# A gated attention and mixture-of-experts layer: GpSimd splits its weight slice ahead of a wait, and the next expert pair's rows are gathered in the middle of the current pair

### What does this kernel compute?

```python
x = x + tanh(g_xattn[0]) * xattn(layernorm(x), ctx_512, ctx_512)   # x: 64 x 128 x 512
x = x + tanh(g_ffn[0]) * ffn(layernorm(x), Wr, Wg, Wu, Wd, Wsg, Wsu, Wsd, Wse)

# xattn: 32 query heads on 8 key/value heads, head size 16, softmax over 128 context rows
# ffn, over all 8192 tokens at once:
probs = softmax(x @ Wr)                       # 32 experts
topw, topi = top_k(probs, 4); topw = topw / sum(topw)
shared = silu(x @ Wsg) * (x @ Wsu) @ Wsd      # 1408 wide
shared = shared * sigmoid(x @ Wse)
# every expert takes the first 64 tokens that chose it (CAP = 64)
xe = zeros(32, 64, 512).at[sel, posc].add(x[tok] * valid)
g = silu(einsum('ech,ehf->ecf', xe, Wg)); u = einsum('ech,ehf->ecf', xe, Wu)   # 352 wide
ye = einsum('ecf,efh->ech', g * u, Wd)
out = shared.at[tok].add(ye[sel, posc] * (w * valid))
```

### Which lines change?

In the first scope, GpSimd's part of the weight split moves ahead of the block that waits for `top_done` (VectorE's mask of the chosen experts). In the second scope, `expert` no longer gathers its own `xe` rows at its start: a new function `gather_x(p + 1)` is called within `expert(p)`, behind its first gather into `eo`, and waits until pair `p`'s rows were transposed and its selection weights computed. The intermediate `y1` moves from `xe` to a buffer shared with `eh` and `ehT`, so ScalarE waits for the sums of the pair before (`eo_done`) before it writes `eh`. VectorE's wait for `eof_set` moves behind its first split and `route_start`.

```diff
--- before.py
+++ after.py
@@ -377,6 +377,10 @@
                         inverse_root(B + 2, stat1, mv1, ve1, rs1, qraw_done, rs1_done)
                     if (B - 2).ok:
                         inverse_root(B - 2, stat2, mv2, ve2, rs2, xn_done, rs2_done)
+                    if weights_split(B):
+                        pool.wait_ge(whi_done, B.pair + 1)
+                        alone(pool, spare_p)
+                        nc.gpsimd.tensor_tensor(w_cols(wgu_l, B.pair), wst_cols, w_cols(wgu_h, B.pair).bitcast(F32), ALU.subtract).then_inc(wlo_done, 1)
                     b = B - 4
                     if b.ok:
 
@@ -394,10 +398,6 @@
                         alone(pool, spare_p)
                         nc.gpsimd.tensor_tensor(chosen[:, bass.ts(b.n, 1), :].rearrange("p a e -> p (a e)"), one_sum[:, :],
                                                 key_of[:, bass.ts(b.n, 1)].to_broadcast([128, NE]), ALU.mult)
-                    if weights_split(B):
-                        pool.wait_ge(whi_done, B.pair + 1)
-                        alone(pool, spare_p)
-                        nc.gpsimd.tensor_tensor(w_cols(wgu_l, B.pair), wst_cols, w_cols(wgu_h, B.pair).bitcast(F32), ALU.subtract).then_inc(wlo_done, 1)
 
                 chain.per_turn = 2 * (1 + 1 + 1 + 1 + 1)
                 iterations(pool, body, chain)
@@ -722,8 +722,10 @@
             hh = [sb(f"hh{i}", [128, TILE], F32R) for i in range(2)]
             hl = [sb(f"hl{i}", [128, TILE], F32R) for i in range(2)]
             xe = sb("xe", [128, ROW])
-            eh = sb("eh", [128, FE])
-            ehT = sb("ehT", [128, 3, 128])
+            ebuf = sb("ebuf", [128, FE + 3 * 128])
+            eh = ebuf[:, 0:FE]
+            ehT = ebuf[:, FE:FE + 3 * 128].rearrange("p (c t) -> p c t", c=3)
+            y1 = ebuf[0:CAP, 0:E]
             eo = sb("eo", [CAP, E])
             cur_idx = sb("cur_idx", [128, 1], U32)
             cur_tok = [sb(f"cur_tok{h}", [CAP, 1], U32) for h in range(2)]
@@ -737,7 +739,6 @@
             edn = ew[:, 0:2 * 3 * E].rearrange("p (h c n) -> p h c n", h=2, c=3)
             xraw = chosen[:, :, :].rearrange("p b e -> p (b e)").rearrange("p (k t) -> p k t", k=KC)
             xeT = top[:, :, :].rearrange("p a n -> p (a n)").rearrange("p (k t) -> p k t", k=KC)
-            y1 = xe[0:CAP, 0:E]
 
 
             zeros = xe[0:1, :]
@@ -785,6 +786,7 @@
             esilu_done, eh_done, ehT_mm, ehT_done, ed_mm = sem("esilu_done"), sem("eh_done"), sem("ehT_mm"), sem("ehT_done"), sem("ed_mm")
             eo_in, eo_out, eo_done, y_done = sem("eo_in"), sem("eo_out"), sem("eo_done"), sem("y_done")
             spare_p2, spare_s2 = sem("spare_p2"), sem("spare_s2")
+            idx_set = sem("idx_set")
             cur_set, wcur_set, eo_zero = sem("cur_set"), sem("wcur_set"), sem("eo_zero")
             eof_set, weq_done, cur_w_set, cur_e_set = sem("eof_set"), sem("weq_done"), sem("cur_w_set"), sem("cur_e_set")
 
@@ -895,27 +897,30 @@
                 pool.wait_ge(route_out, 32)
                 pool.wait_ge(slots_done, 1)
 
-                def expert(p, rows_before):
-
+                def gather_x(p):
                     wait(pool, xeT_mm, p)
-                    wait(pool, eo_done, 2 * p)
+                    wait(pool, cur_w_set, p)
                     alone(pool, spare_p2)
-                    nc.gpsimd.tensor_copy(cur_idx[:, :], slot_idx[:, bass.ts(p, 1)])
+                    nc.gpsimd.tensor_copy(cur_idx[:, :], slot_idx[:, bass.ts(p, 1)]).then_inc(idx_set, 1)
+                    pool.wait_ge(idx_set, p + 1)
+                    alone(pool, spare_p2)
+                    nc.gpsimd.indirect_dma_start(out=xe[:, :], out_offset=None, in_=xn_dram,
+                                                 in_offset=bass.IndirectOffsetOnAxis(ap=cur_idx[:, 0:1], axis=0)).then_inc(xe_in, 16)
+
+                def expert(p, rows_before, more):
+
                     for h in range(2):
                         last = nc.gpsimd.tensor_copy(cur_tok[h][:, :], half_tok[:, h, bass.ts(p, 1)])
                     last.then_inc(cur_set, 1)
                     pool.wait_ge(cur_set, p + 1)
-                    alone(pool, spare_p2)
-                    nc.gpsimd.indirect_dma_start(out=xe[:, :], out_offset=None, in_=xn_dram,
-                                                 in_offset=bass.IndirectOffsetOnAxis(ap=cur_idx[:, 0:1], axis=0)).then_inc(xe_in, 16)
-
-
                     pool.wait_ge(rows_out, 16 * rows_before)
                     alone(pool, spare_p2)
                     for h in range(2):
                         nc.gpsimd.indirect_dma_start(out=eo[:, :], out_offset=None, in_=out_rows,
                                                      in_offset=bass.IndirectOffsetOnAxis(ap=cur_tok[h][:, 0:1], axis=0),
                                                      bounds_check=TOK - 1, oob_is_err=False).then_inc(eo_in, 16)
+                        if h == 0 and more:
+                            gather_x(p + 1)
                         pool.wait_ge(eo_done, 2 * p + h + 1)
                         alone(pool, spare_p2)
                         nc.gpsimd.indirect_dma_start(out=out_rows, out_offset=bass.IndirectOffsetOnAxis(ap=cur_tok[h][:, 0:1], axis=0),
@@ -924,11 +929,12 @@
                         pool.wait_ge(eo_out, 32 * p + 16 * h + 16)
                         alone(pool, spare_p2)
 
-                expert(0, 1)
+                gather_x(0)
+                expert(0, 1, True)
                 with pool.Fori(1, NT - 2) as p:
-                    expert(p, p + 1)
-                expert(NT - 2, NT - 2)
-                expert(NT - 1, NT - 1)
+                    expert(p, p + 1, True)
+                expert(NT - 2, NT - 2, True)
+                expert(NT - 1, NT - 1, False)
 
             @block.scalar
             def _(act):
@@ -962,6 +968,7 @@
                                 nc.scalar.activation(xeT[:, :, :].rearrange("p k t -> p (k t)"), p_x[:, :], ACT.Copy).then_inc(xeT_done, 1)
                             if f == e.gu:
                                 act.wait_ge(eg_mm, e.p + 1)
+                                wait(act, eo_done, 2 * e.p)
                                 nc.scalar.activation(eh[:, :], p_y[:, 0:FE], ACT.Silu).then_inc(esilu_done, 1)
                             if f == e.ht:
                                 act.wait_ge(ehT_mm, e.p + 1)
@@ -1039,12 +1046,11 @@
                         chain.wait(dve)
                         nc.vector.tensor_copy(cur_e[:, :], e_of[:, 0:1]).then_inc(slots_done, 1)
 
-                dve.wait_ge(eof_set, 2)
-
                 def body(i, pairs):
                     if is_first(i):
                         split_x(0, x_first)
                         route_start()
+                        dve.wait_ge(eof_set, 2)
                     for f in range(FC):
                         dve.wait_ge(silu_done, FC * i + f + 1)
                         dve.wait_ge(u_mm, FC * i + f + 1)
```

### What does the profiler show before the change?

How to read it: one execution, slowest core, us unless ns; L and a number is a source line. 1 busy time by engine, 2 the same in 40 slices (tenths; PEclk the granted TensorE clock), 3 DMA queues, 4 the chain that set the end, 5 groups by cost and what they waited for, 6 DMA issues and landing times.

```text
span 2353.3 us, 41796 instructions
## 1 busy us (share of the span) xinstructions
PE 2300.9 (98%) x12545; PEld 1775.7 (75%) x12545; DVE 1137.8 (48%) x2218; ACT 804.6 (34%) x1440; POOL 585.7 (25%) x1395
## 2 busy tenths in 40 slices
PE   7999999999998999999999999999999999999899
PEld 5777777777776877777777777778777787777577
DVE  6888888888886842232323323233222332223132
ACT  6888888888885111010110101011010110101010
POOL 5666666666663100000000000000000000000000
PEclk9999999999998999999999999999999999999899
DMA  3555455455545132222222222223222132223221
GB/s 81 137 145 140 133 142 141 138 136 142 143 131 169 19 116 79 85 96 80 84 78 72 106 80 85 78 64 115 78 87 78 62 115 79 87 78 116 85 72 43
DMA packets 271244, 235.10 MB, mean 100 GB/s; under 512 B 122337, under 2 KB 198113, under 8 KB 271202
## 3 DMA queue, kind: packets, MB, share of 16 engines
q1 hardware_dynamic: 266850, 221.90, 31.4%
q0 software_dynamic: 4352, 12.65, 1.7%
HBM read 161.88 MB, written 71.57 MB: 99 GB/s over the span
## 4 chain that ended last, share of the span: by engine, by line
PE 66%; DVE 1%; DMA 1%; issue 0%; DVEq 0%; POOL 0%; POOLq 0%
PE acc L1117 7%; PE p_u L1133 7%; PE p_u L1135 7%; PE p_u L1134 7%; PE acc L1118 7%; PE acc L1119 7%; PE p_g L1133 7%; PE p_g L1135 7%; PE p_g L1134 7%; PE p_x L1165 2%; PE p_y L1152 2%; PE p_x L1152 2%; PE p_x L1143 0%; DMA out_dram<-eo,cur_tok 0%; DMA rows<-out_dram 0%
## 5 line engine op out<-in xcount | busy, mean ns | idle before, releaser
L1051 DVE TENSOR_TENSOR act_f<-p_u,act_f 128x512 f32<-128x512 f32 x176 | 121.7, 691 | 998.1 <-PE p_u L1135 998.0
L956 ACT ACTIVATE act_f<-p_g 128x512 f32<-128x512 f32 x176 | 105.3, 598 | 1219.1 <-PE p_g L1135 1198.2
L559 DVE TENSOR_REDUCE negmax<-p_max 128x8 f32<-128x1024 f32 x256 | 313.2, 1223 | 80.9 <-PE p_max L701 67.3
L1117 PE MATMUL acc<-wd_h,hh 128*128 128x512 f32 x704 | 280.5, 398 | 0.0
L1133 PE MATMUL p_u<-xh,wgu_h 128*128 128x512 f32 x704 | 274.1, 389 | 4.0 <-DVE act_f L1051 4.0
L1133 PE MATMUL p_g<-xh,wgu_h 128*128 128x512 f32 x704 | 275.6, 391 | 0.0
L1118 PE MATMUL acc<-wd_l,hh 128*128 128x512 f32 x704 | 275.3, 391 | 0.0
L1119 PE MATMUL acc<-wd_h,hl 128*128 128x512 f32 x704 | 275.1, 391 | 0.0
L1135 PE MATMUL p_g<-xh,wgu_l 128*128 128x512 f32 x704 | 274.0, 389 | 0.0
L1135 PE MATMUL p_u<-xh,wgu_l 128*128 128x512 f32 x704 | 273.9, 389 | 0.0
L1134 PE MATMUL p_g<-xl,wgu_h 128*128 128x512 f32 x704 | 273.9, 389 | 0.0
(11 more groups left out here) (142 smaller groups left out, 3581.3 us busy)
## 6 DMA issues: line engine op xcount, KB each, us to landing
ew<-in_L_ffn_Wg_dram SPq DMA_DIRECT2D x32, 704.0 KB, 6.0
ew<-in_L_ffn_Wu_dram SPq DMA_DIRECT2D x32, 704.0 KB, 7.3
xs<-in_x_dram SPq DMA_DIRECT2D x64, 256.0 KB, 2.7
xres<-in_x_dram SPq DMA_DIRECT2D x64, 256.0 KB, 2.8
out_dram<-x SPq DMA_DIRECT2D x64, 256.0 KB, 2.0
xn_rows<-xn SPq DMA_DIRECT2D x64, 256.0 KB, 3.0
xn_cols<-xnT SPq DMA_DIRECT2D x64, 256.0 KB, 2.5
rows<-out_dram SPq DMA_DIRECT2D x16, 1024.0 KB, 5.3
```

Source lines behind the costliest of these rows:

```text
L559: nc.vector.tensor_reduce(negmax[c % 2][:, :].rearrange("p (g i) -> p i g", i=G), p_max[:, :, :].rearrange("p a (h g t) -> p (a h) g t", g ...
L1117: mm(acc[:, j, :], a[:, t], wd_h[:, f, :], start=(f == 0), stop=False)
```

### How long did it take before?

| what | value |
|---|---|
| time, median of 3 (lowest to highest) | 2355.34 us (2355.14 to 2355.68) |
| the profiled execution | 2355.15 us, span 2353.3 us |
| TensorE matmul busy | 2300.9 us (98%) |
| VectorE busy | 1137.8 us (48%) |
| ScalarE busy | 804.6 us (34%) |
| GpSimd busy | 585.7 us (25%) |

### What was predicted before the run?

TensorE, busy 98% of the span, was taken to bound both scopes. Gather 13.9 us plus weight slice 11 us made 25 us, so 2330 us, 8 in 10 between 2324 and 2341 us.

### What happened to the run time?

Run time stayed within half a per cent, down by 0.26%.

The changed kernel took 2349.3 us (2347.4 to 2350.7, ten runs) against 2355.3 us before: a ratio of 0.9974, 95% interval 0.9964 to 0.9984. That is 6 us or 0.26% faster, where 25 us were forecast. The profiled execution took 2349.18 us, its span is 2347.1 us.

The account below looks back on a forecast made before the run.

Parts of the forecast that it names:

- the earlier place of GpSimd's weight slice: Attention loop: query stacks come 0.95 us sooner, so nearly all 9.6 us of TensorE's waits for them go; taken as 11 us.
- gather part: Tile 14, second scope: TensorE's 11.2 us wait for pair 14's rows goes whole, plus 2.7 us of reduced clock; 13.9 us.
- fits into that idle time: Attention loop: GpSimd stood idle 2.58 us before the mask came at 402.8, ScalarE's high part ready at 401.5; slice 0.95 us.
- The strongest way to a slower kernel: Slice's wait for ScalarE holds up in-order GpSimd, mask work comes late: 2357 us; slower by over 0.2% given 0.01.
- The forecast price of 16 us: In the slower case, each of 32 slices costs TensorE 0.5 us more instead of 0.33 us less, eating up the gather's 13.9 us.
- The premise that less GpSimd work ahead of the query stacks frees TensorE: Attention loop: TensorE's waits for query stacks, 0.33 us each, are less than the 0.95 us gained, so nearly all should go.
- The average of 0.33 us over 29 waits: TensorE waited for the query stacks 29 times, 9.6 us in all, 0.33 us each.
- ScalarE's new wait ahead of `eh`: Second scope: it asks for sums done a chunk earlier, so it costs nothing.
- VectorE's moved wait: Said to be worth nothing, since TensorE has transposes to do there.

### Why the prediction missed: the slice landed on VectorE's norm

**The main cause.** The prediction gave 11 us of gain to the earlier place of GpSimd's weight slice and 25 us to the whole change, down to 2330 us. The change gave 6 us (2349.3 us against 2355.3 us): with the slice put back behind the mask block and the gather part kept, the kernel took 2343.0 us, so the slice's move cost 6.3 us. The slice, put into GpSimd's own idle time, started 0.08 us before VectorE's second norm (`xn`, 128x512 elements), and the norm then took 1.14 us instead of 0.54 us, ending 0.28 us after the slice. The slice met 32 of the norm's 64 calls, and the mean over all of them went from 544 to 834 ns. The failed step is that the 0.95 us slice "fits into that idle time" of 2.58 us and brings the query stacks 0.95 us sooner. It fitted GpSimd's queue, and nothing was asked of what the other engines did in those 0.95 us. The trace of the kernel before had the answer: in the turn read, ScalarE's high part, which the slice waits for, ended at 401.48 us, and the norm ran from 401.83 to 402.37 us, so a slice of 0.95 us started behind the high part had to meet it.

**That it is this collision** is shown by a pair of runs. With VectorE's norm moved one step earlier, so that it ends before the slice starts, and everything else of the changed kernel kept, the time was 2330.9 us. With the same norm order and the slice back behind the mask it was 2341.9 us. So the early place is worth 11.0 us where the norm is out of its way, and costs 6.3 us (2349.3 against 2343.0 us) where it is not. That the forecast of 11 us for the slice and 2330 us in all meets the figures of the kernel without the collision is in part luck: in the traces of the two runs, 11.3 us apart, the attention scope gives 9.6 us, and the other 1.7 us come from the second scope, which the slice does not touch; there, behind a short wait, TensorE's granted clock was 0.57 for 3.2 us with the slice late and 1.00 with it early.

**Where the 0.95 us of each turn went.** Times are counted from the start of ScalarE's high part of the weight slice (`wgu_h`). In the kernel before, GpSimd's mask block (which waits for VectorE's mask of the chosen experts) started at 1.83 us and the key stacks `ks`, which stand ahead of the query stacks `qs`, at 4.57 us. In the changed kernel the mask block started at 2.43 us, 0.60 us late by the norm. Within it, `one_sum` took 0.30 us longer under VectorE's next norm. And the turn now ended in a 0.24 us instruction with 0.41 us of "issue" behind it, where the two gaps around the slice had been 0.13 us together, 0.28 us less. These are 1.18 us lost against the 0.95 us saved, and the key stacks started at 4.81 us, 0.24 us later than before.

So TensorE's waits for the query stacks stayed (9.8 against 9.6 us), and its transposes of the norm came late as well: they started 0.77 us after the start of the matmuls ahead of them instead of 0.55 us. Over 28 turns of the loop the 6.45 us by which the attention scope grew in the traces are 0.23 us a turn, about those 0.22 us. With the norm moved ahead and the slice early they started after 0.55 us again, and the key stacks at 4.16 us.

The Trainium skill, "SBUF — State Buffer", section "Who interferes with whom", says that a VectorE instruction in a 2-port mode, which a `tensor_scalar` can take when its operands allow it, and a GpSimd instruction cannot hold the shared port pair together, and that whichever is issued first keeps the other out for its whole length. The traces agree in the main, in both orders: the norm ended 0.28 us after the slice that had started first, and `one_sum`, started 0.09 us after a norm, took 0.56 us instead of 0.26 us. Two things are finer than that sentence. The norm had 0.28 us left behind the slice and not its whole 0.54 us, and a slice of 0.22 us that started 0.08 us ahead of it did not lengthen it at all, so it did not stand still for the whole of the slice. And the start that the trace records does not settle who waits: with the norm moved ahead and the slice early, `one_sum` started 0.04 to 0.05 us after the next norm in 17 turns and kept its 0.25 us, and that norm took 0.58 us. The same section names VectorE instructions with two SBUF inputs as contending with GpSimd's reads; `is_top` under the slice took 0.56 us instead of 0.28 us. The port itself is not seen in any run; the durations are.

**The strongest way to a slower kernel** was told with the wrong mechanism. It was to be GpSimd's wait for ScalarE in its in-order queue. That wait came as foreseen (31 times, 47.0 us), but it lay in idle time: with the slice cut to one column in 44 and the same waits kept (46.6 us) the kernel took 2327.1 us, 4.3 us less than with the thin slice behind the mask block. The mask work did come late, by the norm. The forecast price of 16 us was also more than twice the 6.3 us that the early slice cost.

**The premise that less GpSimd work ahead of the query stacks frees TensorE** was right: in both kernels with the slice cut to one column in 44, and in the one with the norm moved ahead and the slice early, one wait was left. The average of 0.33 us over 29 waits hid that one: it takes 1.8 us in all of these kernels, and the other 28 took 7.8 us, 0.28 us each.

**The gather part** was right in mechanism and nearly in size: 13.9 us forecast for issuing the gather of the last expert pair's rows earlier, 12.6 us measured with that part alone. TensorE's wait of 11.2 us for these rows went, and so did the half-speed stretch behind it. What came less is seen at the start of tile 15, where TensorE waits once more for VectorE. In the kernel before, these windows show that wait and what follows (start:end, length, five engines' busy time with counts, PEclk, DMA share, GB/s):

```profile
2255.80:2258.80 3.00, 0.41 (x2) 0.00 (x0) 3.00 (x5) 0.00 (x0) 0.00 (x0) 1.00 0.00 0
2258.80:2262.00 3.20, 3.15 (x15) 2.60 (x16) 1.14 (x3) 0.60 (x1) 0.00 (x0) 1.00 0.88 328
```

and in the changed kernel:

```profile
2248.00:2251.00 3.00, 0.46 (x3) 0.03 (x1) 2.97 (x6) 0.00 (x0) 0.00 (x0) 1.00 0.00 0
2251.00:2254.50 3.50, 3.48 (x9) 2.76 (x10) 1.12 (x2) 0.60 (x1) 0.00 (x0) 0.55 0.80 300
```

The wait is as long (2.64 and 2.56 us), but behind it the granted clock was 1.00 before and 0.55 after, which costs 3.5 x 0.45 = 1.6 us; with the gather part alone it was 0.55 in such a stretch too. With that, 13.9 us become 12.3 us, near the 12.6 us measured. ScalarE's new wait ahead of `eh` and VectorE's moved wait cost nothing that the traces show, as forecast. That the clock falls behind this short wait is not a trait of the change: it stayed at full speed in the run with the norm moved ahead and the slice early, and fell in the one with the norm moved ahead and the slice late.

**The range** of 2324 to 2341 us allowed the slice's part to shrink to zero, but not below: the price of a loss was given to the chance of a slower kernel only, and not to the sum of a gain in one part with a loss in the other.

### What carries over to other kernels?

Before work of GpSimd is moved into its idle time, look at what VectorE does in that stretch: its norm and `is_top`, which both work from SBUF to SBUF, were stretched by GpSimd or stretched it, and what hung on them paid. Not every such instruction is: VectorE's statistics of 128x512 elements (`st`) and the slice ran beside each other in the kernel before and kept their 0.69 and 0.95 us. When two engines collide, first try the order of steps on the other engine; here one moved step of VectorE made the move worth 11.0 us instead of a loss of 6.3 us. Put two independent parts of a change through the sum with a sign each: one may gain while the other loses, and a range that ends at "this part is worth nothing" is too narrow.

### What did the runs show of the hardware?

- A norm of VectorE met by an instruction of GpSimd was lengthened, or lengthened it: 0.54 us became 1.14 us under a 0.94 us slice, and GpSimd's 0.26 us became 0.56 us under a norm. The lengthened instruction shows no wait in the profile; only its duration grows.
- The end of GpSimd's loop turn: 0.41 us of "issue" stood ahead of `ks` when the turn ended in a 0.24 us instruction (11.2 us over the loop), and none when it ended in the 0.95 us slice, which reads as if the long instruction covered the way back to the loop's start. It decided nothing here: it is there in the fastest kernel that leaves nothing out (2330.9 us) too.
- Waits of TensorE of 2.4 to 2.8 us at the same place of the program (the start of tile 15) were followed by a granted clock of 1.00 in three kernels and of 0.50 to 0.58 in the other five, over the next 3.2 us; in the changed kernel that cost 1.6 us. The length of the wait does not sort them: 2.76 us was followed by 1.00 and 2.38 us by 0.57.
